# A rotation, the table products and the weight splits moved later, and the remainder columns of the first FFN weight in one group

**Profile.** How to read it: one execution, slowest core, us unless ns; L and a number is a source line. 1 busy time by engine, 2 the same in 40 slices (tenths; PEclk the granted TensorE clock), 3 DMA queues, 4 the chain that set the end, 5 groups by cost and what they waited for, 6 DMA issues and landing times.

```text
span 3537.1 us, 84952 instructions
## 1 busy us (share of the span) xinstructions
PE 3272.2 (93%) x28000; PEld 2798.4 (79%) x28000; DVE 2651.5 (75%) x8031; ACT 2164.2 (61%) x6535; POOL 1762.3 (50%) x1088
## 2 busy tenths in 40 slices
PE   3899897999999999999999999999999999999997
PEld 2777776788878888888888788888888888888886
DVE  6776778777787777777777777777777777777774
ACT  2555556666675656566666756566666667565653
POOL 5211124645465555556455655555564556555550
PEclk9999999999999999999999999999999999999999
DMA  4000010000001000100000010001000000100001
GB/s 110 4 5 6 3 46 32 1 1 0 12 29 37 2 0 0 41 13 25 1 0 12 30 37 2 0 0 41 14 25 1 0 12 29 37 2 0 0 0 48
DMA packets 45091, 58.42 MB, mean 17 GB/s; under 512 B 15632, under 2 KB 32012, under 8 KB 44696
## 3 DMA queue, kind: packets, MB, share of 16 engines
q1 hardware_dynamic: 43288, 50.84, 4.6%
q0 software_dynamic: 1536, 4.20, 0.4%
HBM read 50.83 MB, written 4.19 MB: 16 GB/s over the span
## 4 chain that ended last, share of the span: by engine, by line
PE 56%; ACT 16%; DVE 15%; issue 12%; ACTq 1%; DVEq 0%; DMA 0%; POOL 0%; POOLq 0%; SPq 0%
PE S L582 10%; PE A L468 6%; PE A L470 5%; PE A L469 5%; PE A L640 5%; PE O L560 3%; ACT L923 3%; PE T L488 3%; DVE t L1239 3%; ACT Pr L908 3%; ACT PT L918 3%; DVE qr L1235 3%; PE T L540 2%; PE S L628 2%; ACT G L938 2%
## 5 line engine op out<-in xcount | busy, mean ns | idle before, releaser
L1535 POOL TENSOR_TENSOR qr<-qr,t 128x512 f32<-128x512 f32 x448 | 592.9, 1324 | 1074.0 <-DVE t L1239 1074.0
L908 ACT ACTIVATE Pr<-Pr,nm 128x128 f32<-128x128 f32 x1536 | 594.7, 390 | 341.3 <-DVE nm L1178 341.3
L468 PE MATMUL A<-Wh,xsh 128*128 128x512 f32 x1344 | 578.2, 430 | 14.5 <-DVE xT L1331 14.5
L470 PE MATMUL A<-Wh,xsl 128*128 128x512 f32 x1344 | 532.5, 396 | 0.0
L469 PE MATMUL A<-Wl,xsh 128*128 128x512 f32 x1344 | 531.8, 396 | 0.0
L1544 POOL TENSOR_TENSOR rn<-ssq,minus_half 128x32 f32<-128x32 f32 x96 | 520.8, 5425 | 0.0
L1178 DVE CUSTOM_DVE_ANT_0 Pr<-S,mk 128x128 f32<-128x128 f32 x1920 | 425.1, 286 | 37.2 <-issue 37.0
L1556 POOL TENSOR_TENSOR qr<-qr,rn 128x512 f32<-128x512 f32 x384 | 441.4, 1180 | 7.5
L582 PE MATMUL S<-OT,Wo 128*128 128x256 f32 x1792 | 415.5, 380 | 7.7 <-DVE G L1304 5.2
L918 ACT ACTIVATE PT<-T 128x512 f32<-128x512 f32 x480 | 261.3, 595 | 216.1 <-PE T L540 216.1
L582 PEld LDWEIGHTS S<-OT,Wo 128*128 128x128 f32 x1792 | 335.3, 190 | 58.3 <-DVE G L1304 6.1
(11 more groups left out here) (148 smaller groups left out, 7964.0 us busy)
## 6 DMA issues: line engine op xcount, KB each, us to landing
Wraw<-in_l_wqkv SPq DMA_DIRECT2D x72, 256.0 KB, 2.9
W1raw<-in_l_w SPq DMA_DIRECT2D x6, 1364.0 KB, 5.9
Wo<-in_l_wo SPq DMA_DIRECT2D x6, 1024.0 KB, 5.6
W<-in_l_w SPq DMA_DIRECT2D x6, 640.0 KB
kept<-hT SPq DMA_DIRECT2D x8, 256.0 KB, 2.5
qr<-kept SPq DMA_DIRECT2D x1, 2048.0 KB, 8.2
tab<-in_tab_l SPq DMA_DIRECT2D x6, 256.0 KB, 3.4
Wraw<-in_wq SPq DMA_DIRECT2D x4, 256.0 KB, 6.1
```

Source lines behind the costliest of these rows:

```text
L468: mm(ps[:, :], xsh[:, k, toks], Wh[:, k, kind, cols], start=(k == 0 and b.q.kind == "L"), stop=False)
L470: last = mm(ps[:, :], xsl[:, k, toks], Wh[:, k, kind, cols], start=False, stop=(k == KD - 1))
L908: last = f(x, x, ACT.Exp, bias=nm[:, u % 2, i:i + 1], scale=-1.0, accum_out=rs[:, u % 2, i:i + 1])
L1535: p.tensor_tensor(chunk(slot), chunk(slot), t2[:, slot % 2, :], ALU.add).then_inc(g_add, 1)
```

**Old kernel.**

| | before |
|---|---|
| median of 3 runs | 3542.87 us (3537.3 to 3544.73) |
| profiled execution, own time | 3538.89 us |
| its span in the trace | 3537.1 us |
| granted TensorE clock, mean | 0.995 |
| TensorE busy (matmul) | 3272.2 us, 93% |
| TensorE weight loads | 2798.4 us, 79% |
| VectorE busy | 2651.5 us, 75% |
| ScalarE busy | 2164.2 us, 61% |
| GpSimd busy | 1762.3 us, 50% |
| chain that ended last | TensorE 56%, ScalarE 16%, VectorE 15%, issue 12% |

**Reference program.**

```python
h = take(weight * (mask_u < 0.9) / 0.9, ids)                # 8 sequences x 256 tokens, DIM 256
h = h + global_attention(layernorm(h))                      # 16 heads of 64, causal
y = layernorm(h)
for i in range(6):                                          # DEPTH
    y = local_attention(shift_tokens(y), ...) + y           # window 64, l2norm of q and k, rotary
    # ffn(shift_tokens(y)) + y, where for its input x
    xn = (x - mean) / sqrt(var + 1e-5) * g + bln
    a, gate = split(xn @ W1 + b1, 2)                        # W1: 256 x (2 * 682)
    y = a * gelu(gate) @ W2 + b2 + y
return h + y
```

**Change tried.** The local step's order changes on three engines. On VectorE `rotate` 2 moves behind the maxima of unit 1 and the layer norm's output, and the table products of a new layer's first step move behind the variance. On GpSimd the first weight split of such a step moves behind the root and four additions. On ScalarE the load of the Gelu table moves ahead of the fifth chunk's eviction, and the eviction of unit 1's transposed probabilities ahead of the load of the Exp table. The host lays the two remainders of W1 side by side as one group of 128 columns (gate in 0 to 41, the other half in 64 to 105, padded with zeros); `up` 2 makes both, `up` 5 does only one group, and VectorE multiplies the remainder in by itself (`hidden_rest`), which then frees bank A0. In the global step, `values` 0 moves behind a projection, `squares` into the exponentials, `rotate` 2 and an eviction behind others.

```diff
+FULL = (MT - 1) * P
+W1N = 2 * FULL + P
...
             def up(b, slot):
-                ps = take(f"A{UP_BANK[slot]}", *((a_gelu, 3 * b.n_f + slot + 1) if slot < 3 else (v_hid, 3 * b.n_f + slot - 2)))
+                n_h = 4 * b.n_f
+                ps = take(f"A{UP_BANK[slot]}", *((a_gelu, 3 * b.n_f + slot + 1) if slot < 2 else (v_hid, n_h + slot - 1)))
...
-                base = HID if slot < 3 else 0
+                base = FULL if slot < 3 else 0
                 for m in (2 * (slot % 3), 2 * (slot % 3) + 1):
-                    n = P if m < MT - 1 else MLAST
-                    to, cols = ps[0:n, (m % 2) * SEQ:(m % 2 + 1) * SEQ], slice(base + m * P, base + m * P + n)
+                    if slot == 5 and m == MT - 1:
+                        break
+                    at = base + m * P if m < MT - 1 else 2 * FULL
+                    to, cols = ps[:, (m % 2) * SEQ:(m % 2 + 1) * SEQ], slice(at, at + P)
...
-                held["A0"] = [(a_q, NCH * b.n_q), (a_gelu, 3 * b.n_f)]
+                held["A0"] = [(a_q, NCH * b.n_q), (v_hid, 4 * b.n_f)]
...
     # ScalarE, global step: squares(b) inside exps(b, 0); gelus: the remainder from rows 64 to 105
     # ScalarE, local step
                 if b.q:
                     evac_chunk(b, 3)
+                if ffn:
+                    warm_table(b, 0, ACT.Gelu)
+                if b.q:
                     evac_chunk(b, 4)
...
                 if ffn:
-                    warm_table(b, 0, ACT.Gelu)
                     gelus(b, 0)
                     gelus(b, 1)
                     gelus(b, 2)
+                if b.a:
+                    evac_p(b, 1)
+                if ffn:
                     warm_table(b, 1, ACT.Exp)
-                if b.a:
-                    evac_p(b, 1)
...
+            def hidden_rest(b):
+                dve.wait_ge(pe_w1, 6 * b.n_f + 3)
+                dve.wait_ge(a_gelu, 3 * b.n_f + 3)
+                gated(b, 2, MT - 1, MLAST).then_inc(v_hid, 1)
...
     # VectorE, local step
-                if first and b.q.kind == "L":
-                    layer_tables(b)
                 if b.a:
                     scale_p(b, 0)
...
                 if b.f:
                     variance(b)
+                if first and b.q.kind == "L":
+                    layer_tables(b)
                 if b.q:
                     rotate(b, 0)
...
                 if b.f:
                     normalise(b)
-                if b.q:
-                    rotate(b, 2)
                 if b.a:
                     maxima(b, 1)
                 if ffn:
                     affine(b)
                     normal_rest(b)
+                if b.q:
+                    rotate(b, 2)
                 if b.a:
                     evac_o(b, 0)
                     scale_p(b, 1)
...
                     norms(b, 0)
+                if ffn:
+                    hidden_rest(b)
                 if b.a:
                     maxima(b, 2)
...
     # GpSimd
-                if start:
-                    for x in later[0:1] if b.a else later:
+                if start and b.a is None:
+                    for x in later:
                         cut_qkv(*x)
                 if b.f:
                     root(b)
...
                 if start and b.a:
+                    cut_qkv(*later[0])
                     cut_qkv(*later[1])
```

More of the change, by code:

```diff
@@ L131, in tower_kernel @@
             gu = before_stack.enter_context(nc.sbuf_tensor("gu", [P, SEQS * TT, DIM], f32))
-        W1h = sb("W1h", [P, KD, 2 * HID], f32r)
+        W1h = sb("W1h", [P, KD, W1N], f32r)
         W2 = sb("W2", [P, MT, DIM])
@@ L136, in tower_kernel @@
         with ExitStack() as raw_weights:
-            W1raw = raw_weights.enter_context(nc.sbuf_tensor("W1raw", [P, KD, 2 * HID], f32))
-        W1l = sb("W1l", [P, KD, 2 * HID], f32r)
+            W1raw = raw_weights.enter_context(nc.sbuf_tensor("W1raw", [P, KD, W1N], f32))
+        W1l = sb("W1l", [P, KD, W1N], f32r)
         G = sb("G", [P, MT, SEQ])
@@ L637, in down @@
                     pe.wait_ge(w_2, 32 * (b.d.layer + 1))
-                    pe.wait_ge(v_hid, 3 * (b.n_d + 1))
+                    pe.wait_ge(v_hid, 4 * (b.n_d + 1))
                 for m in range(MT):
@@ L645, in body @@
             def body(b):
-                held["A0"] = [(a_q, NCH * b.n_q), (a_gelu, 3 * b.n_f)]
+                held["A0"] = [(a_q, NCH * b.n_q), (v_hid, 4 * b.n_f)]
                 held["A1"] = [(a_q, NCH * b.n_q), (v_out, b.n_d), (a_gelu, 3 * b.n_f)]
-                held["A2"] = [(v_res, b.n_a), (v_hid, 3 * b.n_f)]
+                held["A2"] = [(v_res, b.n_a), (v_hid, 4 * b.n_f)]
                 if b.a:
@@ L675, in global_step @@
                     ln_spread(b)
-                values(b, 0)
                 turn_qk(b, 2)
                 project(b, 4)
+                values(b, 0)
                 scores(b, 2)
@@ L899, in exps @@
                                      accum_out=rs[:, u % 2, j:j + 1])
+                        if a == 0 and u == 0 and b.f:
+                            squares(b)
                     last.then_inc(a_x, 1)
@@ L936, in gelus @@
                 for m in (2 * slot, 2 * slot + 1):
-                    n = P if m < MT - 1 else MLAST
-                    last = f(G[0:n, m, :], A[UP_BANK[slot]][0:n, (m % 2) * SEQ:(m % 2 + 1) * SEQ], ACT.Gelu,
-                             bias=bG[0:n, m:m + 1])
+                    n, rows = (P, slice(0, P)) if m < MT - 1 else (MLAST, slice(DH, DH + MLAST))
+                    last = f(G[0:n, m, :], A[UP_BANK[slot]][rows, (m % 2) * SEQ:(m % 2 + 1) * SEQ], ACT.Gelu,
+                             bias=bG[rows, m:m + 1])
                 last.then_inc(a_gelu, 1)
@@ L955, in global_step @@
                 exps(b, 0)
-                if b.f:
-                    squares(b)
                 evac_chunk(b, 1)
@@ L1025, in local_step @@
                     gelus(b, 2)
-                    warm_table(b, 1, ACT.Exp)
                 if b.a:
                     evac_p(b, 1)
+                if ffn:
+                    warm_table(b, 1, ACT.Exp)
                 if later and not start:
@@ L1296, in evac_o, with gated @@
                 v.tensor_copy(OT[:, 2 * u:2 * u + 2, :], O[:, :].rearrange("p (a q) -> p a q", a=2)).then_inc(v_ot, 1)
+            def gated(b, slot, m, n):
+                at = (m % 2) * SEQ
+                return v.scalar_tensor_tensor(G[0:n, m, :], A[UP_BANK[slot]][0:n, at:at + SEQ],
+                                              par[0:n, ds(b.f.layer, 1), 4 + m], G[0:n, m, :], ALU.add, ALU.mult)
+            def hidden_rest(b):
+                dve.wait_ge(pe_w1, 6 * b.n_f + 3)
+                dve.wait_ge(a_gelu, 3 * b.n_f + 3)
+                gated(b, 2, MT - 1, MLAST).then_inc(v_hid, 1)
             def hidden(b, slot):
@@ L1301, in hidden @@
                 dve.wait_ge(a_gelu, 3 * b.n_f + slot - 2)
[L1302 to L1306, removed]
+                for m in range(2 * (slot - 3), min(2 * (slot - 3) + 2, MT - 1)):
+                    last = gated(b, slot, m, P)
                 last.then_inc(v_hid, 1)
@@ L1360, in global_step @@
                 maxima(b, 1)
-                rotate(b, 2)
                 if b.f:
                     normalise(b)
-                evac_o(b, 0)
                 evac_q(b, 2)
                 evac_k(b, 2)
+                rotate(b, 2)
+                evac_o(b, 0)
                 scale_p(b, 1)
@@ L1569, in cut_w1 @@
                     pool.wait_ge(a_w1h, 2 * b.q.layer + k + 1)
-                    for c in (slice(0, HID), slice(HID, 2 * HID)):
+                    for c in (slice(0, W1N // 2), slice(W1N // 2, W1N)):
                         last = p.tensor_tensor(W1l[:, k, c], W1raw[:, k, c], W1h[:, k, c].bitcast(f32), ALU.subtract)
@@ L1638, in tiles @@
         return halves(padded, P)
-    b1 = x["L0_ffn_b1"]
+    b1, w1 = x["L0_ffn_b1"], x["L0_ffn_W1"]
+    gates = tiles(b1[:, HID:])
+    gates[DH:DH + MLAST, :, MT - 1] = gates[0:MLAST, :, MT - 1].copy()
+    rest = np.zeros((DEPTH, DIM, 2, DH), w1.dtype)
+    rest[..., 0:MLAST] = np.stack([w1[:, :, FULL:HID], w1[:, :, HID + FULL:]], 2)
+    w1 = np.concatenate([w1[:, :, 0:FULL], w1[:, :, HID:HID + FULL], rest.reshape(DEPTH, DIM, P)], 2)
     params = np.concatenate([halves(x["L0_ffn_ln_g"], P), halves(x["L0_ffn_ln_b"], P), tiles(b1[:, :HID]),
-                             tiles(b1[:, HID:]), halves(x["L0_ffn_b2"], P)], 2)
+                             gates, halves(x["L0_ffn_b2"], P)], 2)
     arrays = {
@@ L1650 @@
         "l_qk_scale": np.stack([x["L0_ffn_q_scale"], x["L0_ffn_k_scale"]], 1).reshape(DEPTH, 1, -1),
-        "l_wo": x["L0_ffn_Wo"], "l_par": params, "l_w1": x["L0_ffn_W1"], "l_w2": x["L0_ffn_W2"],
+        "l_wo": x["L0_ffn_Wo"], "l_par": params, "l_w1": w1, "l_w2": x["L0_ffn_W2"],
         **constants(),
```

**Effect.** New time over old: 0.9661, so faster.

The changed kernel takes 3421.64 us (median of 4 runs, 3418.61 to 3422.96) against 3541.45 us for the kernel before in the same comparison: a ratio of 0.9661, 95% interval 0.9644 to 0.9678, 120 us less. The profiled execution took 3421.15 us, its span is 3419.3 us.

A forecast was written before the change was run, and what follows sets the result against it. The prediction took TensorE, busy for 93% of the span, to bound the kernel. Gains of 34, 55, 10 and 5 us made 104; less 15 for new waits, about 89 us were left: 3,454 us, between 3,425 and 3,490.

The forecast's parts named there:

- the largest term: TensorE's wait for the layer norm's output in the local steps: nearly all of it back, 55 us.
- The norm wait, 55 us: TensorE's wait for the layer norm's output, 59.9 us in 47 steps: nearly all back once rotation 2 moves, 55 us.
- ScalarE's order, 10 us: Unit 1's exponentials start earlier, no Exp table load before the probabilities' eviction: 10 of the values' 36.6 us wait back.
- 15 us for new waits: New short waits on bank A0 and on the fifth chunk's eviction behind the moved rotation may cost 15 us.
- a way to 3,559 us: Rotation and remainder product hold fifth chunk and bank A0 every step: 110 us against 94; chance of slower 0.03.
- The remainder group, 34 us: Two W1 remainders as one group on TensorE: six matmuls, 0.70 us, fewer in each of 48 steps, 34 us.
- 5 us for later tables: Later table products take away part of TensorE's 14.5 us wait behind the feed-forward residual, 5 us.
- The global step, 0 us: Moves in the global step: the prediction has no term for them.

**Why the prediction was wrong: two orders that need each other, a global step left out, a saving spent elsewhere.**

The forecast was 3,454 us, 3,425 to 3,490; measured were 3,421.6 us, 3 us below the range. Direction and the largest term were right; the sizes of five other terms were not. That it came so near is partly luck: terms that were too small by 57 us in all stood against one that was too large by 27.

**The main cause.** The kernel was faster because two orders changed together: VectorE finishes the layer norm's output before its third rotation, and ScalarE loads the Gelu table while it would wait for that rotation and evicts the probabilities ahead of the Exp table. With all moves of order and without the remainder group the kernel took 3,428.9 us, 112 of the 120 us. Of the inner loop's step of 60.00 us, the rotation alone took off 0.51 us and ScalarE's order alone 0.05; all moves together took off 1.77, and no other move acts within that loop. The remainder group took off another 0.62. With either order put back alone the kernel took 3,500 us.

**The norm wait, 55 us, and ScalarE's order, 10 us.** The prediction booked TensorE's wait for the layer norm's output to the moved rotation, and counted ScalarE's order as a gain by itself. The wait went as forecast, from 59.9 to 4.3 us. But the rotation alone gave 20 us (3,521.3 us): TensorE then waited 77.2 us at the values (the product with the transposed probabilities) instead of 36.6, because the eviction of the projections' fifth chunk waited 1.07 us for the moved rotation and pushed two table loads, Gelu and the probabilities' eviction back. ScalarE's order alone gave nothing in the inner loop either: it took away the wait of 0.37 us at the values, but put the fifth chunk's eviction behind the Gelu table's load, and TensorE waited 0.36 us more for that chunk's bank ahead of `up` 2. With both in place the Gelu table loads while the chunk has to wait anyway. Between TensorE's starts, 1.59 us of the step then went ahead of `up` 0 and 0.44 us at the values, and 0.21 us came back ahead of `up` 2, which is close to the measured 1.77. In the whole kernel the values' wait fell by 23 us (36.6 to 13.6) where 10 had been counted.

**15 us for new waits.** The prediction set these aside for bank A0 and for the fifth chunk behind the rotation, and feared that both would be held in every step, for 2.3 us, on a way to 3,559 us. It named the right place, but `up` 2 waits there for 0.2 us in 39 of the steps, about 9 us in all: the Gelu table's load takes up most of the time for which the chunk waits, and ends less than 0.3 us behind the rotation. The remainder's own product costs bank A0 nothing that the trace shows: in one step it ends at 1716.0, and TensorE next fills the bank at 1720.8.

**The remainder group, 34 us.** It gave 7. The prediction took a saving of 0.70 us in every one of 48 steps. About 0.62 us were saved in 32 steps, 20 us together, and on the whole nothing in 12 others at or near the starts of layers. Of the 20 us, 12 went again at three starts of layers. In the one looked at closely VectorE stood idle longer (5.74 us against 3.49), TensorE waited 3.06 us against 0.90, and its clock fell to half for some 6 us. Why VectorE stood idle longer stays open.

**The start of a layer, 5 us for later tables.** With all moves of order and the old remainders, the steps at the start of a layer fell by 3.0 to 5.4 us, where an inner step fell by 1.8: about 11 us more than their share over five starts. Which move did that, the table products, the weight splits or the local order, was not tried alone.

**The global step, 0 us.** This is the step that put the forecast out of its range. The diff moved four parts of the global step, and the prediction gave them nothing, without a reason. They are worth 17.6 us: with them put back the kernel took 3,439.2 us, and TensorE's waits of 18.2 us ahead of the first unit's values and of 8.8 us for the layer norm's squares are back. Those waits stood in the trace of before (17.4 and 8.8 us in its global steps), in plain sight. With 17.6 us more the sum gives 3,436 us, and the measured time lies within the width that the range had.

So, against the forecast of 89 us, the global step added 18; the moves in the local steps gave some 94 us, new waits included, where 55 + 10 + 5 - 15 = 55 had been counted, 39 more; and the remainder group gave 27 less. That makes 119 of the measured 120.

**What to carry to other kernels.**

A wait of the busiest engine is worth its length only if no other result is late just behind it, and if the move that ends it makes nothing else late: here the move that ended a wait of 1.34 us gave 0.51 us of a step alone, and the one that ended a wait of 0.37 us gave 0.05, because it opened another of 0.36. Before summing, follow each feeder to the next thing the engine asks for, with the move in place. A wait of 0.1 to 0.2 us that the view of the waits leaves out still counts when it comes in every step: the times between starts show it. And list the waits by stage and give every moved line of a diff its stage: the stages that run a few times and the first steps of a loop held nearly 30 us here (17.6 and 11).

**What the runs showed of the hardware.**

TensorE's clock fell behind a wait at a layer's start. In the changed kernel the engine was idle for 3.06 us, and the granted clock of the next 6 us is 0.50, 1.2 instead of 2.4 GHz: 32 score matmuls took 1.99 us instead of 1.10. After a wait of 0.90 us at the same place, with the remainders as before, it stayed at 1.00. So a wait that grew by 2.2 us cost 5. At two other starts it fell behind waits of 3.58 and 2.58 us (0.72 over the next 6 us); behind a wait of 2.47 us in the kernel before it did not. The Trainium skill, page "TensorE: Matmul & The Clock Gate", section "Part 1: The HAM clock gate", has the clock pass from 2.4 to 1.2 GHz according to how busy the engine has been; the two levels are those of these rows.

A table load on ScalarE costs 1.28 us in every step (1767.24 to 1768.52 in one step of the kernel before), and the 1-column call that brings it about starts at 1768.54. The Trainium skill, page "ScalarE: Activation LUTs", section "What ACT_TABLE_LOAD costs", gives about 1283 ns for the load, as here, and a further drain of about 1380 ns; no drain shows in these rows, where the load starts 0.02 us after the eviction ahead of it has ended.
